# Box sums of the second phase on VectorE instead of GpSimd, in a binarized residual block

## The chip, the cores and the metric

The kernel runs on the 8 cores of one Trainium2 chip. Each core computes 32 of the 256 output channels of the block for all 32 images; the first convolution, all of whose channels the second one needs, is computed in full on every core. The metric is the device time of the slowest core, in microseconds. In the profile PE is TensorE (PEld its weight loads), DVE is VectorE, ACT is ScalarE, POOL is GpSimd, SP is SyncE.

## The reference

The block is two 3x3 convolutions on binarized inputs and weights, each with a batch norm over all images, a residual sum and a two-slope maxout:

```python
def _L0_conv_ref(x, ...):
    a1 = binary_activation(x, alpha_a1, beta_a1)          # alpha * (sign((x - beta) / alpha) + beta)
    out = batchnorm(conv3x3(a1, binarize_weight(w1)), g1, b1)
    out = out + x
    out = maxout(out, pos1, neg1)                         # pos * relu(x) - neg * relu(-x)
    x1 = out
    a2 = binary_activation(out, alpha_a2, beta_a2)
    out = batchnorm(conv3x3(a2, binarize_weight(w2)), g2, b2)
    out = out + x1
    out = maxout(out, pos2, neg2)
    return out
```

x has 32 images of 256 channels of 28 x 28. A binarized weight is sign * alpha + beta, with one alpha and one beta per output channel. So a convolution is that of signs with signs, times alpha, and beside it beta times the sum of the input signs over all channels and the 3x3 window: the box sum.

## The kernel before

The program is written engine by engine; semaphores are the only order between engines, and each engine runs its list in the order written. Images are handled one by one, and box sums in quads of four images (QUAD = 4, QUADS = 8).

The first phase (to about 250 us) makes the first convolution of all images and gathers the statistics of its batch norm. The second phase is a loop over m, written out on each engine with its own body. It finishes image m of the first block and, some images later, does the second convolution of a quad. In it g is (m - 6) // 4 and step is (m - 6) % 4, and image 4g + 3 has had its signs taken when step 0 of g begins.

VectorE in iteration m: `larger_sign(m - 3)` (L947, the maximum of two sets of signs; both inputs in SBUF), `normalize(m, 0)` and `normalize(m, 1)` (L941, the lower and the upper half of an image's channels, from PSUM), and by step: at step 0 `own_branch` (L953) and `own_maxout` (L957) on the core's own channels; at step 1 `copy_channel_sums2(g)` (L968, from PSUM into `sums`); at step 2 `copy_z2(g - 1)` (L962, two copies of the second convolution's output from PSUM); at step 3 `statistics2(g - 1)` (L987, two).

GpSimd in iteration m: `add_input(m)` adds the input image to the lower half in `late` (L1156), released by `normalize(m, 0)`; at step 3 it adds the upper half as well (L1160, in the image with `upper_by_pool`). At steps 1 to 3 it also makes a third each of the box sums of quad g, as long as g < 7: `box_sums(8 + g, step - 1)`, five TENSOR_TENSOR instructions: two for the vertical sum (`vert`, L1137 and L1139), two for the horizontal one (`hor` L1144, `sums` L1145), and one into `box` (L1148). For the last quad, g = 7, VectorE makes them, in `last_box_sums`.

TensorE in iteration m: `finish_spread(m, 0)` and `finish_spread(m, 1)` (L462), which put the box term of the first convolution into the two PSUM banks that `normalize` reads. Ahead of the second of them, except at step 3, stands `finish_input(m)`: four fp32 matmuls (L511) that add the upper half of the input image there; it waits for `normalize(m - 1, 1)`. Between them come `channel_sums` (L449), the second convolution `products2` (L539) in pieces, and `spread2(g - 1)` (L550) at step 1, which adds the box term of quad g - 1 and so waits for `box`.

ScalarE in iteration m: `signs2(m)`, four ACTIVATE (L702, L704), released by the sums in `late`, and by `larger_sign(m - 2)`, which frees the tile of the second set of signs.

The box sums of the first phase, also five instructions on GpSimd per quad, are made by the same `box_sums` and stay where they are.

Of the kernel before, what the change touches and what calls it, by code (L numbers as in the profile page):

```python
# [16 lines left out]
IMAGES, CHANNELS, SIDE = 32, 256, 28  # L17
# [7 lines left out]
QUAD = 128 // OWN  # L25
QUADS = IMAGES // QUAD


PAD_ROWS, PAD_COLS, COL0 = SIDE + 2, SIDE + 2, 2
PLANE = PAD_ROWS * PAD_COLS  # L30
SLOT = HALVES * PLANE + 4
SUMS, BAND = (ROWS + 2) * PAD_COLS, ROWS * PAD_COLS
# [12 lines left out]
START = 6  # L45
# [28 lines left out]
def binary_resnet_block(nc, x, w1, w2, params, ident16, rows16, const32, out):  # L74
# [5 lines left out]
    with ctx:  # L80
        def sb(name, shape, dt):
            return ctx.enter_context(nc.sbuf_tensor(name, shape, dt))

        def sem(name):
            return ctx.enter_context(nc.semaphore(name))
# [10 lines left out]
        box = sb("box", [128, QUADS, TILE], fp16)  # L96
# [3 lines left out]
        sums = sb("sums", [128, SUMS], fp16)  # L100
        vert = sb("vert", [128, BAND + 4], fp16)
        hor = sb("hor", [128, ROWS, SIDE], fp16)
        masks = sb("masks", [128, ROWS, SIDE], fp16)
# [79 lines left out]
        def band(flat, start):  # L183

            return flat[:, start:start + BAND].rearrange("p (r c) -> p r c", c=PAD_COLS)[:, :, 0:SIDE]
# [15 lines left out]
        right_sums = sums[:, 0:TILE].rearrange("p (r c) -> p r c", c=SIDE)  # L201
# [8 lines left out]
        rc = "p (r c) -> p r c"  # L210
# [64 lines left out]
        chan_copied = sem("chan_copied")  # L275
        pool_step = sem("pool_step")
        row_step = sem("row_step")
        box_ready = sem("box_ready")
# [3 lines left out]
        fin_term = sem("fin_term")  # L282
# [514 lines left out]
        def _(dve):  # L797
            ts, tt, stt = nc.vector.tensor_scalar, nc.vector.tensor_tensor, nc.vector.scalar_tensor_tensor
# [3 lines left out]
            def link(ins):  # L802

                steps[0] += 1
                ins.then_inc(small_step, 1)
                dve.wait_ge(small_step, steps[0])
# [138 lines left out]
            def larger_sign(m):  # L945
                dve.wait_ge(signs_done, m + 1)
                tt(inner(m), inner(m), other_sign[:, m % 2, :].rearrange("p (o r c) -> p o r c", o=HALVES, c=SIDE),  # L947
                   ALU.max).then_inc(q2_ready, 1)
# [18 lines left out]
                dve.wait_ge(box_ready, QUADS + g)  # L967
                copy(sums[:, :], term[:, 0, 0:SUMS]).then_inc(chan_copied, 1)  # L968

            def last_box_sums():  # L970

                left = COL0 - 1
                dve.wait_ge(chan_copied, 2 * QUADS)
                link(tt(vert[:, 0:BAND], sums[:, 0:BAND], sums[:, PAD_COLS:PAD_COLS + BAND], ALU.add))
                link(tt(vert[:, 0:BAND], vert[:, 0:BAND], sums[:, 2 * PAD_COLS:2 * PAD_COLS + BAND], ALU.add))
                tt(hor[:, :, :], band(vert, left), band(vert, left + 1), ALU.add)
                link(tt(right_sums, band(vert, left + 2), masks[:, :, :], ALU.add))
                tt(box[:, QUADS - 1, :].rearrange(rc, c=SIDE), hor[:, :, :], right_sums, ALU.add).then_inc(box_ready, 1)

            def statistics2(g):  # L980
                if g < QUADS - 1:
# [85 lines left out]
            for m in range(IMAGES + 3 * QUAD):  # L1067
                g, step = (m - START) // QUAD, (m - START) % QUAD
                if 0 <= m - 3 < IMAGES:
                    larger_sign(m - 3)  # L1070
                if m < IMAGES:
                    normalize(m, 0)
                if step == 0 and 0 <= g < QUADS:
                    own_branch(g)
                if step == 1 and 0 <= g < QUADS:
                    copy_channel_sums2(g)
                    if g == QUADS - 1:
                        last_box_sums()
                if step == 2 and 0 <= g - 1 < QUADS - 1:
                    copy_z2(g - 1)  # L1080
                if m < IMAGES:
                    normalize(m, 1)
                if step == 0 and 0 <= g < QUADS:
                    own_maxout(g)
                if step == 3 and 0 <= g - 1 < QUADS:
                    statistics2(g - 1)
            norm_coefficients2()
            ts(diagonal, ident32, scale2, None, ALU.mult).then_inc(diagonal_ready, 1)
            for k in range(QUADS + AHEAD):
                if k < len(ON_VECTOR):  # L1090
                    g = ON_VECTOR[k]
# [3 lines left out]
                if k >= AHEAD:  # L1095
                    g = k - AHEAD
# [5 lines left out]
        @block.gpsimd  # L1102
        def _(pool):
            tt, copy = nc.gpsimd.tensor_tensor, nc.gpsimd.tensor_copy
            steps = [0]

            def link(ins):

                steps[0] += 1
                ins.then_inc(row_step, 1)  # L1110
                pool.wait_ge(row_step, steps[0])


            def rows2():

                pool.wait_ge(values2_ready, 1)
                pool.wait_ge(rows_ready, 1)
                split_parts(boxval2, tapval2.rearrange("p (o t) -> p o t", o=1), 1, copy, tt, link)
                boxes = boxpart[:, 0, :, :].rearrange("p h a -> p (h a)")
                for r in range(2):  # L1120
                    for j in range(QUAD):
                        at = 64 * r + box_row(j)

                        link(copy(D2[OWN * j:OWN * j + OWN, at:at + BOX_ROWS], boxes[OWN * j:OWN * j + OWN, :]))
                for at, lo, hi in mask_rows:
                    last = copy(D2[:, at:at + hi - lo], tappart[:, 0, :, :].rearrange("p a t -> p (a t)")[:, lo:hi])
                last.then_inc(rows_ready, 1)

            def box_sums(k, part=None):

                g, step, left = k % QUADS, 3 * k, COL0 - 1
                if part in (None, 0):
                    pool.wait_ge(chan_copied, k + 1)
                    if k >= QUADS:

                        pool.wait_ge(fin_term, 2 * QUAD * (k - QUADS + 1))
                    tt(vert[:, 0:BAND], sums[:, 0:BAND], sums[:, PAD_COLS:PAD_COLS + BAND], ALU.add).then_inc(pool_step, 1)  # L1137
                    pool.wait_ge(pool_step, step + 1)
                    tt(vert[:, 0:BAND], vert[:, 0:BAND], sums[:, 2 * PAD_COLS:2 * PAD_COLS + BAND],  # L1139
                       ALU.add).then_inc(pool_step, 1)  # L1140
                    pool.wait_ge(pool_step, step + 2)
                if part in (None, 1):

                    tt(hor[:, :, :], band(vert, left), band(vert, left + 1), ALU.add)  # L1144
                    tt(right_sums, band(vert, left + 2), masks[:, :, :], ALU.add).then_inc(pool_step, 1)  # L1145
                    pool.wait_ge(pool_step, step + 3)
                if part in (None, 2):
                    tt(box[:, g, :].rearrange(rc, c=SIDE), hor[:, :, :], right_sums, ALU.add).then_inc(box_ready, 1)  # L1148

                    pool.wait_ge(box_ready, k + 1)  # L1150

            def add_input(m):
                slot = m % V_SLOTS
                pool.wait_ge(half_loaded[0][m % X_SLOTS], 16 * (m // X_SLOTS + 1))
                pool.wait_ge(fin_used, 2 * m + 1)
                tt(late[:, slot, 0, :], late[:, slot, 0, :], xs[:, m % X_SLOTS, 0, :], ALU.add).then_inc(x_added, 1)  # L1156
                if upper_by_pool(m):
                    pool.wait_ge(half_loaded[1][m % X_SLOTS], 16 * (m // X_SLOTS + 1))
                    pool.wait_ge(fin_used, 2 * m + 2)
                    tt(late[:, slot, 1, :], late[:, slot, 1, :], xs[:, m % X_SLOTS, 1, :], ALU.add).then_inc(upper_added, 1)  # L1160

            for s in range(Q_SLOTS):
                nc.gpsimd.memset(q[:, s, :].bitcast(fp32), 0.0).then_inc(zeroed, 1)
            nc.gpsimd.memset(vert[:, :].bitcast(fp32), 0.0).then_inc(zeroed, 1)
            pool.wait_ge(zeroed, Q_SLOTS + 1)
            pool.wait_ge(masks_loaded, 16)
            for g in range(QUADS):
                box_sums(g)
                if g == 1:
                    rows2()  # L1170

            pool.wait_ge(group_done, GROUPS * IMAGES)
            nc.gpsimd.memset(D_flat[1], 0.0).then_inc(cleared, 1)
            for m in range(IMAGES + 3 * QUAD):
                g, step = (m - START) // QUAD, (m - START) % QUAD
                if m < IMAGES:
                    add_input(m)
                if step and 0 <= g < QUADS - 1:
                    box_sums(QUADS + g, step - 1)
            pool.wait_ge(final_ready, 1)  # L1180
            for g in LINE_BY_POOL:
                pool.wait_ge(normal_ready, ON_VECTOR.index(g) + 1)
                nc.gpsimd.tensor_scalar(spare(g, 0), z2(g), lin2, linbias2, ALU.mult, ALU.add).then_inc(line_ready, 1)
# [72 lines left out]
```

## Time and profile before

| | |
|---|---|
| time, median of 3 runs | 456.02 us (454.65 to 456.07) |
| the profiled execution's own time | 455.13 us |
| its span on the slowest core, core 0 | 453.3 us (others 449.8 to 450.9) |
| busy over the span | PE 371.0, DVE 411.7, ACT 341.4, POOL 183.1 us |
| chain that ended last, by engine | PE 48%, DVE 22%, POOL 16%, issue 8%, ACT 4% |

The span goes from the first to the last instruction of a core. Busy times are sums of recorded durations; a recorded duration includes what an instruction waits for once it has been issued, so a busy engine is not always one that works. The chain is followed back from the last instruction: at each step to what released it.

### The profile page before, as it was taken

What the parts mean: (1) busy time and instruction counts of PE and PEld (TensorE: products, weight loads), DVE (VectorE), ACT (ScalarE), POOL (GpSimd) and SP (SyncE); (2) the same over time, 40 slices, a digit from 0 to 9 for tenths busy, and PEclk for the clock granted to TensorE, in tenths of its full rate; (3) what the DMA queues carried; (4) which work ended last, traced back from release to release, by engine and by line L of the source; (5) the groups of instructions that cost most, each with busy time, mean ns of one, the idle gap of its engine ahead of it and who ended that gap; (6) DMA issues with size and microseconds to landing.
All of it is one profiled execution on the core that took longest, in us unless ns stands there. A gap on an engine that the chain in (4) does not pass through costs nothing.

```text
span 453.3 us, 7897 instructions; the slowest of 8 cores (449.8 to 453.3 us)
## 1 busy us (share of the span) xinstructions
PE 371.0 (82%) x3025; PEld 182.7 (40%) x3025; DVE 411.7 (91%) x624; ACT 341.4 (75%) x430; POOL 183.1 (40%) x159
## 2 busy tenths in 40 slices
PE   0189699999999999999999647786979777695962
PEld 0055354555555555555555212233433333233531
DVE  6679998989989898998989976899899999999886
ACT  1888778788888787887866548888879778797155
POOL 7002105440040400304022007579979798797222
PEclk9999899999999999999999855699998999999987
DMA  8957242423424324322060006785865757641006
GB/s 208 338 179 257 71 144 72 143 79 135 143 74 140 119 95 143 107 107 73 3 211 1 0 1 176 232 238 157 230 205 161 219 172 205 185 147 28 3 35 248
DMA packets 18277, 62.19 MB, mean 137 GB/s; under 512 B 2624, under 2 KB 3008, under 8 KB 18112
## 3 DMA queue, kind: packets, MB, share of 16 engines
q1 hardware_dynamic: 17664, 61.45, 43.5%
q8 instruction: 24, 0.39, 0.4%
q10 hardware_dynamic: 576, 0.24, 0.3%
q14 instruction: 13, 0.11, 0.1%
HBM read 55.26 MB, written 3.21 MB: 129 GB/s over the span
## 4 chain that ended last, share of the span: by engine, by line
PE 48%; DVE 22%; POOL 16%; issue 8%; ACT 4%; DMA 1%; DVEq 0%; POOLq 0%
PE prod L496 37%; POOL late L1156 5%; DVE late L941 4%; PE term L462 3%; DVE conv L957 3%; PE prod L511 3%; POOL late L1160 3%; DVE q L947 2%; POOL hor L1144 2%; ACT conv L643 2%; POOL vert L1137 2%; POOL box L1148 2%; PE prod L539 2%; DVE late L911 1%; DVE late L896 1%
## 5 line engine op out<-in xcount | busy, mean ns | idle before, releaser
L496 PE MATMUL prod<-q,w1t 128*128 128x392 f16 (+3 forms) x1152 | 204.4, 331 | 0.9 <-ACT w1t L724 0.6
L496 PEld LDWEIGHTS prod<-q,w1t 128*128 128x128 f16 x1152 | 107.5, 98 | 85.1 <-issue 14.3
L1137 POOL TENSOR_TENSOR vert<-sums 128x420 f16<-128x420 f16 x15 | 18.1, 1204 | 179.2 <-ACT sums L682 179.2
L702 ACT ACTIVATE q<-late,small 128x784 f16<-128x784 f32 x64 | 66.2, 1034 | 26.7 <-DVE q L947 21.0
L1156 POOL TENSOR_TENSOR late<-late,xs 128x784 f32<-128x784 f32 x32 | 61.1, 1911 | 43.8 <-DVE late L941 42.4
L670 ACT ACTIVATE late<-prod 128x784 int16<-128x784 f32 x64 | 52.7, 824 | 28.1 <-PE prod L496 28.1
L941 DVE SCALAR_TENSOR_TENSOR late<-conv,small,prod 128x784 f32<-128x784 int16 x64 | 64.4, 1020 | 8.7 <-PE prod L462 8.7
L904 DVE TENSOR_TENSOR conv<-conv,late 128x1568 int16<-128x1568 int16 x64 | 66.6, 1041 | 0.1
L911 DVE SCALAR_TENSOR_TENSOR late<-conv,term 128x784 f32<-128x784 int16 x60 | 57.9, 965 | 9.5 <-PE term L462 7.9
L704 ACT ACTIVATE w1t<-late,small 128x784 f16<-128x784 f32 x64 | 65.7, 1027 | 0.0
L896 DVE SCALAR_TENSOR_TENSOR late<-late,prod 128x784 int16<-128x784 int16 x64 | 61.7, 965 | 3.6 <-ACT late L670 3.6
L675 ACT ACTIVATE late<-late 128x784 f32<-128x784 f32 x64 | 54.4, 850 | 3.6 <-DVE late L911 3.6
L638 ACT ACTIVATE q<-xs,small 128x1568 f16<-128x1568 f32 x32 | 54.0, 1687 | 0.0
L511 PE MATMUL prod<-xs,c 128*128 128x392 f32 x96 | 47.0, 622 | 5.7 <-DVE late L941 5.4
L947 DVE TENSOR_TENSOR q<-q,w1t 128x1568 f16<-128x1568 f16 x32 | 43.1, 1346 | 0.4 <-ACT w1t L704 0.4
L539 PE MATMUL prod<-q,w2t 128*32 128x378 f16 (+3 forms) x792 | 39.7, 340 | 3.2 <-DVE conv L962 3.2
L670 ACT ACTIVATE conv<-prod 128x784 int16<-128x784 f32 x32 | 26.4, 824 | 16.2 <-PE prod L496 16.2
L462 PE MATMUL prod<-box,place 64*128 64x392 f16 x136 | 24.3, 369 | 12.7 <-DVE late L941 11.2
L896 DVE SCALAR_TENSOR_TENSOR conv<-conv,prod 128x784 int16<-128x784 int16 x32 | 30.9, 965 | 0.5 <-ACT conv L670 0.4
L511 PEld LDWEIGHTS prod<-xs,c 128*128 128x128 f32 x96 | 19.5, 226 | 23.2 <-DVE late L941 12.3
L539 PEld LDWEIGHTS prod<-q,w2t 128*32 128x32 f16 x792 | 19.7, 99 | 17.9 <-issue 6.1
L462 PE MATMUL term<-box,place 64*128 64x392 f16 x120 | 20.6, 339 | 3.7 <-DVE late L911 3.7
(166 smaller groups left out, 375.4 us busy)
## 6 DMA issues: line engine op xcount, KB each, us to landing
xs<-x SPq DMA_DIRECT2D x32, 784.0 KB, 4.5
xs<-x SPq DMA_DIRECT2D x64, 392.0 KB, 4.3
conv<-late SPq DMA_DIRECT2D x32, 98.0 KB, 3.9
out<-conv SPq DMA_DIRECT2D x8, 392.0 KB, 2.6
conv<-w SPq DMA_DIRECT2D x6, 384.0 KB, 8.1
conv<-w SPq DMA_DIRECT2D x1, 1152.0 KB, 16.7
c<-const ACTq DMA_DIRECT2D x1, 128.0 KB, 9.4
masks<-rows SPq DMA_DIRECT2D x1, 98.0 KB, 16.2
```

The lines of the kernel that those rows point to most:

```text
L462: last = nc.tensor.matmul(bank[:, r, 0:TILE], place[part, n % QUAD, o, :], box[part, n // QUAD, :], start=start, stop=True)
L496: last = nc.tensor.matmul(prod[:, i, r, 0:TILE].rearrange(rc, c=SIDE)[:, part[0], part[1]], w1c[:, GROUP_CHUNKS * i + c, :], window(n, h, ...
L511: nc.tensor.matmul(prod[:, 1, r, 0:TILE], ident32, xs[:, m % X_SLOTS, 1, TILE * r:TILE * r + TILE], start=True, stop=False)
L539: last = nc.tensor.matmul(z2_bank(g, r)[OWN * j:OWN * j + OWN, 0:TILE].rearrange(rc, c=SIDE)[:, part[0], part[1]], w2t[:, h, tap, :], wind ...
L670: nc.scalar.activation(to.rearrange("p (r c) -> p r c", r=2), prod[:, i, :, 0:TILE], ACT.Copy, scale=1.0 / PACK).then_inc(upper_ready, 1)
L702: nc.scalar.activation(inner(m)[:, o, :, :], late[:, slot, o, :].rearrange(rc, c=SIDE), ACT.Sign, bias=bias_sign[:, o:o + 1], scale=scale_ ...
L704: last = nc.scalar.activation(other_sign[:, m % 2, o * PIX:(o + 1) * PIX], late[:, slot, o, :], ACT.Sign, bias=bias_sign[:, o:o + 1], scal ...
L896: stt(to.rearrange("p (r c) -> p r c", r=2), up.rearrange("p (r c) -> p r c", r=2), -PACK, prod[:, i, :, 0:TILE], ALU.mult, ALU.add).then_ ...
L904: tt(whole, whole, hl[:, n % 2, i - 1, :, :].rearrange("p o f -> p (o f)"), ALU.add).then_inc(ready, 1)
L911: stt(z[:, o, :].rearrange("p (r c) -> p r c", r=2), conv[:, n, o, :].rearrange("p (r c) -> p r c", r=2), 1.0, bank[:, :, 0:TILE], ALU.mul ...
L941: stt(late[:, slot, o, :].rearrange("p (r c) -> p r c", r=2), conv[:, m, o, :].rearrange("p (r c) -> p r c", r=2), scale[:, o:o + 1], prod ...
L1156: tt(late[:, slot, 0, :], late[:, slot, 0, :], xs[:, m % X_SLOTS, 0, :], ALU.add).then_inc(x_added, 1)
```

## The change

In the second phase VectorE makes the box sums of every quad, directly behind its copy of the channel sums at step 1, with the five instructions that it had for the last quad. GpSimd's loop in the second phase keeps the adds alone and ends with the last image; its `box_sums` loses the split into parts.

```diff
-            def last_box_sums():
+            def box_sums2(g):
 
                 left = COL0 - 1
-                dve.wait_ge(chan_copied, 2 * QUADS)
+                dve.wait_ge(chan_copied, QUADS + g + 1)
+                dve.wait_ge(box_ready, QUADS + g)
                 link(tt(vert[:, 0:BAND], sums[:, 0:BAND], sums[:, PAD_COLS:PAD_COLS + BAND], ALU.add))
                 link(tt(vert[:, 0:BAND], vert[:, 0:BAND], sums[:, 2 * PAD_COLS:2 * PAD_COLS + BAND], ALU.add))
                 tt(hor[:, :, :], band(vert, left), band(vert, left + 1), ALU.add)
                 link(tt(right_sums, band(vert, left + 2), masks[:, :, :], ALU.add))
-                tt(box[:, QUADS - 1, :].rearrange(rc, c=SIDE), hor[:, :, :], right_sums, ALU.add).then_inc(box_ready, 1)
+                tt(box[:, g, :].rearrange(rc, c=SIDE), hor[:, :, :], right_sums, ALU.add).then_inc(box_ready, 1)
...
                 if step == 1 and 0 <= g < QUADS:
                     copy_channel_sums2(g)
-                    if g == QUADS - 1:
-                        last_box_sums()
+                    box_sums2(g)
...
-            for m in range(IMAGES + 3 * QUAD):
-                g, step = (m - START) // QUAD, (m - START) % QUAD
-                if m < IMAGES:
-                    add_input(m)
-                if step and 0 <= g < QUADS - 1:
-                    box_sums(QUADS + g, step - 1)
+            for m in range(IMAGES):
+                add_input(m)
```

`link` makes the next VectorE instruction wait for the one before. In `box_sums` on GpSimd, now called for the first phase alone, the argument `part` and the wait for `fin_term` are gone; its five instructions are the same.

VectorE's list from the L947 of step 1 in a later quad, before (L941 is `normalize`, L968 the copy of the channel sums, L962 the copy of z):

```order
L947 TENSOR_TENSOR q<-q,w1t 128x2x28x28
L941 SCALAR_TENSOR_TENSOR late<-conv,small,prod 128x784
L968 CAST sums<-term 128x480
L941 SCALAR_TENSOR_TENSOR late<-conv,small,prod 128x784
L947 TENSOR_TENSOR q<-q,w1t 128x2x28x28
```

And of the change, from the same place:

```order
L947 TENSOR_TENSOR q<-q,w1t 128x2x28x28
L941 SCALAR_TENSOR_TENSOR late<-conv,small,prod 128x784
L968 CAST sums<-term 128x480
L975 TENSOR_TENSOR vert<-sums 128x420
L976 TENSOR_TENSOR vert<-vert,sums 128x420
L977 TENSOR_TENSOR hor<-vert 128x392
L978 TENSOR_TENSOR sums<-vert,masks 128x392
L979 TENSOR_TENSOR box<-hor,sums 128x392
L941 SCALAR_TENSOR_TENSOR late<-conv,small,prod 128x784
L947 TENSOR_TENSOR q<-q,w1t 128x2x28x28
```

The five stand between the copy of the channel sums and the second `normalize` of step 1.

GpSimd's list over one quad of the second phase before, from the adds of steps 0 and 1 (L1156 is the add of a lower half, L1160 that of an upper half):

```order
L1156 TENSOR_TENSOR late<-late,xs 128x784 x2
L1137 TENSOR_TENSOR vert<-sums 128x420
L1139 TENSOR_TENSOR vert<-vert,sums 128x420
L1156 TENSOR_TENSOR late<-late,xs 128x784
L1144 TENSOR_TENSOR hor<-vert 128x392
L1145 TENSOR_TENSOR sums<-vert,masks 128x392
L1156 TENSOR_TENSOR late<-late,xs 128x784
L1160 TENSOR_TENSOR late<-late,xs 128x784
L1148 TENSOR_TENSOR box<-hor,sums 128x392
```

And of the change, from the start of the second phase (the lines of the two adds are now L1148 and L1152):

```order
L1165 MEMSET w1t 128x512
L1148 TENSOR_TENSOR late<-late,xs 128x784 x2
L1152 TENSOR_TENSOR late<-late,xs 128x784
L1148 TENSOR_TENSOR late<-late,xs 128x784 x4
L1152 TENSOR_TENSOR late<-late,xs 128x784
```

Only the adds are left: in a quad the four lower halves, of steps 0 to 3, and then the upper half of step 3.

## Rows read from the trace of the kernel before

**Rows 1.** Table of stages, one quad: length; busy PE, PEld, DVE, ACT, POOL; clock; DMA.
```profile
371.24:390.41 19.17, 14.83 (x192) 6.57 (x192) 19.17 (x20) 15.30 (x17) 16.05 (x10) 1.00 0.66 190
```

**Rows 2.** Timeline of VectorE, one quad from step 1: start, recorded us, engine, line.
```profile
335.50 0.96 DVE L947 TENSOR_TENSOR q<-q,w1t 128x1568 f16<-128x1568 f16 x1
336.39 1.02 DVE L941 SCALAR_TENSOR_TENSOR late<-conv,small,prod 128x784 f32<-128x784 int16 x1
337.33 0.64 DVE L968 CAST sums<-term 128x480 f16<-128x480 f32 x1
...
338.84 1.40 DVE L947 TENSOR_TENSOR q<-q,w1t 128x1568 f16<-128x1568 f16 x1
...
341.10 0.55 DVE L962 COPY conv<-term 128x392 f32<-128x392 f32 x1
...
346.55 1.02 DVE L987 BATCH_NORM_STATS2 zst<-conv 128x6 f32<-128x392 f32 x2
347.49 1.55 DVE L947 TENSOR_TENSOR q<-q,w1t 128x1568 f16<-128x1568 f16 x1
...
349.91 1.28 DVE L953 TENSOR_SCALAR conv<-conv,small 128x784 f32<-128x784 f32 x1
...
352.06 2.68 DVE L957 SCALAR_TENSOR_TENSOR conv<-conv,prm 128x784 f32<-128x784 f32 x1
```

**Rows 3.** Timeline of GpSimd over the same quad.
```profile
337.55 1.86 POOL L1156 TENSOR_TENSOR late<-late,xs 128x784 f32<-128x784 f32 x1 [2.80 <-DVE late L941]
339.37 1.64 POOL L1137 TENSOR_TENSOR vert<-sums 128x420 f16<-128x420 f16 x1
...
346.35 1.86 POOL L1156 TENSOR_TENSOR late<-late,xs 128x784 f32<-128x784 f32 x1
348.18 2.59 POOL L1160 TENSOR_TENSOR late<-late,xs 128x784 f32<-128x784 f32 x1
...
352.07 1.85 POOL L1156 TENSOR_TENSOR late<-late,xs 128x784 f32<-128x784 f32 x1
```

**Rows 4.** Timeline of VectorE, last quad: first box sum instruction, and the one behind the fifth.
```profile
424.72 0.38 DVE L974 TENSOR_TENSOR vert<-sums 128x420 f16<-128x420 f16 x1
...
426.52 1.03 DVE L962 COPY conv<-prod 128x392 f32<-128x392 f32 x2
```

**Rows 5.** Timeline of TensorE in one quad, from step 2; in brackets idle before, and releaser.
```profile
356.90 0.82 PE L539 MATMUL prod<-q,w2t 128*32 128x351 f16 x16
358.18 1.55 PE L511 MATMUL prod<-xs,c 128*128 128x392 f32 x4 [0.46 <-DVE late L941]
359.67 0.34 PE L462 MATMUL prod<-box,place 64*128 64x392 f16 x2
...
362.78 0.34 PE L462 MATMUL prod<-box,place 64*128 64x392 f16 x2
```

**Rows 6.** Timeline of TensorE around the two longest idle times of the second phase.
```profile
315.77 0.51 PE L550 MATMUL prod<-box,place 64*128 64x392 f16 x2 [3.46 <-POOL box L1148]
316.21 2.89 PE L511 MATMUL prod<-xs,c 128*128 128x392 f32 x4
319.03 0.34 PE L462 MATMUL prod<-box,place 64*128 64x392 f16 x2
...
417.91 4.74 PE L539 MATMUL prod<-q,w2t 128*32 128x392 f16 x72 [3.19 <-DVE conv L962]
```

**Rows 7.** Table of stages behind those idle times; the clock stands before the last two.
```profile
317.00:318.00 1.00, 1.00 (x3) 0.66 (x2) 1.00 (x2) 1.00 (x2) 1.00 (x1) 0.50 1.08 282
418.00:419.00 1.00, 1.00 (x16) 0.49 (x20) 1.00 (x1) 1.00 (x3) 0.92 (x2) 0.50 0.00 0
```

**Rows 8.** Timeline of VectorE behind the spread at 319.03.
```profile
319.42 1.03 DVE L941 SCALAR_TENSOR_TENSOR late<-conv,small,prod 128x784 f32<-128x784 int16 x1 [1.36 <-PE prod L462]
```

**Rows 9.** Timeline of VectorE: the L947 of step 1 in quads 0 and 6.
```profile
298.43 0.96 DVE L947 TENSOR_TENSOR q<-q,w1t 128x1568 f16<-128x1568 f16 x1
412.18 0.97 DVE L947 TENSOR_TENSOR q<-q,w1t 128x1568 f16<-128x1568 f16 x1
```

More of the change, by code:

```diff
@@ L1127, in rows2, with box_sums @@
                 last.then_inc(rows_ready, 1)
[L1129 to L1150, printed above, removed]
+            def box_sums(k):
+                step, left = 3 * k, COL0 - 1
+                pool.wait_ge(chan_copied, k + 1)
+                tt(vert[:, 0:BAND], sums[:, 0:BAND], sums[:, PAD_COLS:PAD_COLS + BAND], ALU.add).then_inc(pool_step, 1)
+                pool.wait_ge(pool_step, step + 1)
+                tt(vert[:, 0:BAND], vert[:, 0:BAND], sums[:, 2 * PAD_COLS:2 * PAD_COLS + BAND],
+                   ALU.add).then_inc(pool_step, 1)
+                pool.wait_ge(pool_step, step + 2)
+                tt(hor[:, :, :], band(vert, left), band(vert, left + 1), ALU.add)
+                tt(right_sums, band(vert, left + 2), masks[:, :, :], ALU.add).then_inc(pool_step, 1)
+                pool.wait_ge(pool_step, step + 3)
+                tt(box[:, k, :].rearrange(rc, c=SIDE), hor[:, :, :], right_sums, ALU.add).then_inc(box_ready, 1)
+                pool.wait_ge(box_ready, k + 1)
             def add_input(m):
```

## The prediction

> **What bounds the kernel now.** I read the table of stages first, then the timelines of VectorE and GpSimd over one quad, then TensorE's.
>
> In the second phase the program repeats itself every 19.17 us, once per quad of images, and in such a quad VectorE is busy for all 19.17 us, against 14.83 for TensorE, 15.30 for ScalarE and 16.05 for GpSimd [rows 1]. So what counts is VectorE's list of instructions, and how long each really takes.
>
> The timelines show that part of this "busy" is waiting [rows 2, 3]. L947 at 338.84 took 1.40 us, where the one at 335.50 took 0.96. GpSimd's add (L1156) ran from 337.55 to 339.41; L947 ended 0.83 later, at 340.24. The same holds for L953 (it ended at 351.19, 0.42 behind the end of L1160 at 350.77) and for L957 (it ended at 354.74, 0.82 behind the add that ended at 353.92). It works the other way round too: L1160, issued at 348.18, ended 1.73 behind the end of L947 at 349.04, and L1137, issued at 339.37, ended 0.77 behind that at 340.24. So these VectorE instructions, whose tensors all lie in SBUF, and GpSimd's adds exclude each other for whole instructions. Whoever started first finishes; when both wait, VectorE, which asked earlier, goes next (L947 at 347.49 ahead of L1160). Those that read PSUM (L941, L968, L962) and the statistics (L987) don't take part: L968 at 337.33 and L987 at 346.55 go on while an add starts or runs.
>
> An instruction's successor starts some 0.07 before its recorded end. Without waits a quad is 8 x 0.94 (L941), 4 x 0.89 (L947), 0.57 (L968), 1.0 (two L962), 0.94 (two L987), 0.48 (L953) and 0.88 (L957; both as behind a wait, with 0.13 for the head that a wait hides, less 0.07): 14.9 us. The other 4.3 are waits for GpSimd.
>
> **The change, part by part.** GpSimd loses five instructions a quad for quads 0 to 6: of its 16.05 us, the five adds take 4 x 1.86 + 2.59 = 10.0, so 6.0 go [rows 1, 3]. VectorE gets five, between L968 and the second L941 of step 1. Quad 7 has them on VectorE already: from the first of them to the instruction behind the last it took 426.52 - 424.72 = 1.80 us, with GpSimd at rest [rows 4].
>
> The Trainium skill (VectorE: DVE Perf Modes, section on the TRN2 errata) gives 58 cycles and one per two 16-bit elements, at 0.96 GHz: an estimate of 1.36 us for the five, and by it the sum would be 7 x 0.44 = 3.1 us lower. The measured 1.80 stands, since three of the five wait for the one before.
>
> The new VectorE wait for box_ready costs nothing, since VectorE itself counted it up a quad before; the wait for the copy lies inside what follows. TensorE's wait for GpSimd's box ends, since the box is now ready a good half quad before its use. ScalarE needs 15.30 / 4 = 3.8 us an image and, in the times below, has over 6 from each release to the L947 that needs it. The x loads hang on the adds, which come no later against their use three images on.
>
> What remains is the meeting of VectorE and GpSimd. I go through a quad from the L947 of step 1 (t = 0), each start worked out from the rows.
> Step 1: L941 at 0.89, L968 at 1.83. The add starts 1.16 behind the start of that L941 (336.39 to 337.55), so it runs from 2.05 to 3.91. The first vert addition is ready at 2.5 and has both inputs in SBUF, as L947 has: it waits until 3.91 and ends 0.25 later (0.38, less the 0.13 by which L947 is shorter behind a wait). With the other four (1.80 - 0.38) the second L941 starts at 5.58 instead of 2.40.
> Step 2: L947 6.52, L941 7.41, copies 8.35, L941 9.36; add 8.57 to 10.43.
> Step 3: L947 10.30, held until 10.43, at nearly no cost; L941 11.19 and 12.13, statistics 13.07; add 12.35 to 14.21, with L1160 queued behind.
> Step 0: L947 14.01, held until 14.21, ends at 15.04; L1160 ends 1.73 later, at 16.77. L941 14.97. L953, at 15.91, waits for 16.77 and ends at 17.19; the next add ends at 18.92. L941 17.12; L957, at 18.06, waits for 18.92 and ends at 19.76. The next L947 starts at 19.68.
> So a quad takes **19.68 instead of 19.17**: 1.8 of work is added, about 1.3 of waits saved.
>
> Next, TensorE. Its fp32 matmuls of step 2 (L511) are released by the second L941 of step 1, which now ends at 6.60 instead of 3.4. Before them it had a spread and the 16 matmuls of 0.82 [rows 5], released by the L941 that ends at 1.91, and is done at about 3.1. Idle for 3.6 us, then. The rows show what followed the two longest idle times of the loop, 3.46 us before 315.77 and 3.19 before 417.91 [rows 6]: the granted clock was 0.50, that is 1.2 GHz, in 317 to 318 and in 418 to 419 [rows 7], and L511 took 2.89 for 1.55. Full clock: from the start of L511 it is 1.49 to its spread and 4.60 to that of step 3 [rows 5], and VectorE can start 0.39 behind a spread's start (319.03 to 319.42) [rows 6, 8]. That is 6.69 + 1.49 + 0.39 = 8.57 and 11.68, ahead of the L941 at 9.36 and 12.13: no cost. At half clock the spread comes 2.82 behind (316.21 to 319.03), so 1.33 later, and the two L941 can't start before 9.90 and 13.02. Step 3 then runs: add 12.89 to 14.75, statistics 13.96, L947 ready at 14.90. L1160 has started at 14.75 and holds it until 16.60; the next L941 starts at 17.34, L953 slips in at 18.28 just ahead of the add, that add ends at 20.56, L957 at 21.38: **21.3 a quad**. Where the half clock sets in earlier and costs TensorE only 0.95, the same steps give 20.9. I take 21.1.
>
> Quad 0 has no copies and no statistics (nothing precedes it). Gone through in the same way, its L947 waits for the adds in their place: 19.7, or 20.2 at half clock.
>
> **The sum.** From the L947 of step 1 in quad 0 to that in quad 6 it is 298.43 to 412.18, 113.75 us [rows 9]. At full clock six quads make 118.1: +4.3. At half clock 20.2 + 5 x 21.1 = 125.7: +12.0. Behind it, TensorE's last chain (L539) is released by the copy of z, 417.91 - 412.18 = 5.73 behind that L947 [rows 6, 9]. Now the copies start at 7.41 and TensorE at 8.50: +2.8. In all +7.1 or +14.8, against the profiled execution's own 455.13: 462.2 or 469.9. I expect one quad of six to keep the clock (-1.4): 468.5. The median of the runs is 0.9 above the profiled execution, so 469.
>
> **The rivals.** *Full clock*: the idle 3.6 us don't bring the half clock, or not in time. For: two cases are few, and a fall that comes late costs little. Against: both brought it within the next two microseconds. 462.2 and 0.9: 463.
>
> *The vert addition doesn't wait*: 16-bit, flat and short, it might run beside the add. Then step 1 ends 1.27 earlier, a quad takes 18.4, TensorE idles 2.3 us only, and the sum is 6 x 18.41 - 113.75 = -3.3 and +1.5 at the end: 454, faster by 0.4%. With a wait of w in each of seven quads it is -1.8 + 7w, so this side is decided below w = 0.26. Against it: L947 is 16-bit too and waited. The Trainium skill (SBUF — State Buffer, section Who interferes with whom) has a VectorE instruction with two SBUF inputs blocked by a GpSimd one that reads SBUF, whichever came second; by it this rival falls.
>
> *GpSimd out of the way*: with 6 us less to do it might no longer meet VectorE at all. Then a quad is 14.9 + 1.8 = 16.7, and 113.75 becomes 100.2: about 442, whatever the end does. Against: the five adds stay, each released by a L941 that is followed within 2 us by something they exclude. The Trainium skill (Perfetto Trace Analysis, section Optimizing GPSIMD Operations) says to prefer other engines; the trace bears it out for an instruction (L1137 1.64, on VectorE 0.38), not for the engine that is full.
>
> *No change*: waits saved and work added cancel (19.68 against 19.17 is close), with full clock and an end that is hidden: 456.
>
> **How the numbers follow.** Half clock in most quads 0.58, full clock 0.25, some other slower course 0.05; vert without a wait 0.05, GpSimd out of the way 0.03, no change 0.04. This kernel can be told from itself by about 0.3%, 1.4 us. So faster 0.08, same 0.04, slower 0.88. The range goes from 460 (full clock, with what the replay may miss) to 474: six quads of 21.3 and the first 20.2 give +15.7, and a longer half clock in the last chain 1.7 more, on the median's footing.
>
> **What would show it.** In the profile after: seven first vert additions of about 1.6 us instead of 0.38, the other four at 0.36 to 0.38; L947 of step 2 at 0.96; quads of 20.9 to 21.3, or 19.7 where the clock holds; TensorE idle for 3.6 us ahead of L511 in step 2, then 2.8 instead of 1.5 for it; VectorE waiting for TensorE at L941 in steps 2 and 3, which it doesn't now; L947 of step 0 at about 2.5 us; no wait of TensorE for the box. The prediction is wrong if vert runs beside the add, or if L953 and L957 find GpSimd at rest.

## The result and the profile after

The changed kernel took **472.25 us** (median of 4 runs, 471.76 to 474.12), and the kernel before 455.33 (4 runs on the same chip, 453.59 to 456.07). The ratio is 1.0385, with a 95% interval from 1.0341 to 1.0428: slower by 3.85%. Ratios here compare executions at the usual clock; in the experiments a few executions, with one die at a lower granted clock and 3 to 8% longer, are left out of the ratios but not of the medians. The forecast was 469.0 with a range of 460 to 474. The profiled execution took 474.12 us, its span is 472.1, and the granted clock of its cores 0.913 to 0.930 on average, where before it was 0.938 to 0.945.

The page of the profile after, its first lines and two groups of instructions (busy time, mean ns of one, idle time ahead of them and what ended it):

```profile
span 472.1 us, 7898 instructions; the slowest of 8 cores (466.6 to 472.1 us)
PE 380.2 (81%) x3025; PEld 185.4 (39%) x3025; DVE 416.5 (88%) x659; ACT 341.8 (72%) x430; POOL 137.0 (29%) x124
L941 DVE SCALAR_TENSOR_TENSOR late<-conv,small,prod 128x784 f32<-128x784 int16 x64 | 65.1, 1024 | 16.3 <-PE prod L462 16.3
L511 PE MATMUL prod<-xs,c 128*128 128x392 f32 x96 | 52.2, 681 | 29.1 <-DVE late L941 29.1
```

GpSimd lost 46 us (183.1 before), yet VectorE's busy time rose only from 411.7 to 416.5, for seven times five new instructions: some of its waits for GpSimd went. So of the 18.8 us by which the span grew, only 4.8 are busy time of VectorE; the rest is idle time of it. Two idle times stand out. TensorE's ahead of L511 rose from 5.7 to 29.1 us, and VectorE's ahead of L941 from 8.7 to 16.3. TensorE's own busy time rose by 9 us for the same 3025 matmuls: it ran longer at the lower clock.

VectorE's timeline over one quad, from the L947 of step 1 to the next, beside [rows 2]; a bracket holds idle time and its releaser:

```profile
340.13 0.96 DVE L947 TENSOR_TENSOR q<-q,w1t 128x1568 f16<-128x1568 f16 x1
...
342.63 1.64 DVE L975 TENSOR_TENSOR vert<-sums 128x420 f16<-128x420 f16 x1
...
345.69 1.02 DVE L941 SCALAR_TENSOR_TENSOR late<-conv,small,prod 128x784 f32<-128x784 int16 x1
346.63 0.97 DVE L947 TENSOR_TENSOR q<-q,w1t 128x1568 f16<-128x1568 f16 x1
...
350.24 1.03 DVE L941 SCALAR_TENSOR_TENSOR late<-conv,small,prod 128x784 f32<-128x784 int16 x1 [0.76 <-PE prod L462]
...
352.73 1.03 DVE L941 SCALAR_TENSOR_TENSOR late<-conv,small,prod 128x784 f32<-128x784 int16 x1 [0.57 <-PE prod L462]
354.44 1.03 DVE L941 SCALAR_TENSOR_TENSOR late<-conv,small,prod 128x784 f32<-128x784 int16 x1 [0.69 <-PE prod L462]
...
356.34 2.07 DVE L947 TENSOR_TENSOR q<-q,w1t 128x1568 f16<-128x1568 f16 x1
...
362.36 0.96 DVE L947 TENSOR_TENSOR q<-q,w1t 128x1568 f16<-128x1568 f16 x1
```

The first vert addition, 0.38 us long with GpSimd at rest [rows 4], takes 1.64. The second L941 of step 1 starts 5.56 behind the quad's first row, where before it started 2.40 behind it. L947 of step 2 meets nothing any more (0.97). Then three L941 wait for TensorE, 2.0 us in all, and this quad is 362.36 - 340.13 = 22.23 us long.

GpSimd over the same quad, beside [rows 3]:

```profile
342.18 1.86 POOL L1148 TENSOR_TENSOR late<-late,xs 128x784 f32<-128x784 f32 x1 [2.80 <-DVE late L941]
...
355.73 1.85 POOL L1152 TENSOR_TENSOR late<-late,xs 128x784 f32<-128x784 f32 x1
```

The add of step 1 ends at 342.18 + 1.86 = 344.04, and the vert addition at 344.27, 0.23 later: it was held by that add. The add of the upper half, 355.73 to 357.58, holds the L947 of 356.34 in the same way (it ends 0.83 behind).

TensorE, beside [rows 5, 6]: one row of the quad before, three of that quad, and its last chain:

```profile
328.56 1.19 PE L539 MATMUL term<-q,w2t 128*32 128x378 f16 x24
...
346.81 2.95 PE L511 MATMUL prod<-xs,c 128*128 128x392 f32 x4 [3.63 <-DVE late L941]
349.69 0.51 PE L462 MATMUL prod<-box,place 64*128 64x392 f16 x2
350.13 2.15 PE L539 MATMUL prod<-q,w2t 128*32 128x378 f16 x24
...
435.75 5.78 PE L539 MATMUL prod<-q,w2t 128*32 128x392 f16 x72 [5.04 <-DVE conv L962]
```

The table of stages for it (length; busy PE, PEld, DVE, ACT, POOL; clock; DMA), beside [rows 1, 7]:

```profile
345.00:347.00 2.00, 0.19 (x1) 0.22 (x2) 1.97 (x5) 0.01 (x1) 0.00 (x0) 0.67 0.82 242
347.00:350.00 3.00, 3.00 (x6) 1.06 (x6) 2.48 (x4) 2.32 (x3) 1.32 (x1) 0.50 0.04 12
350.00:353.00 3.00, 3.00 (x40) 1.16 (x42) 2.19 (x3) 2.27 (x3) 0.52 (x1) 0.58 0.59 162
```

TensorE idles for 3.63 us, the clock falls within that time (0.67 in the two microseconds around its end) and stays at 0.50, the level of 1.2 GHz, for three more. So L511 took 2.95 us. And it doesn't end there: the 24 matmuls of L539 behind the next spread took 2.15, where the same 24 took 1.19 in the quad before, in which the clock was back by then. That is why not only the L941 of step 2 but both of step 3 come late.

The answers to [rows 9] are the L947 of step 1 in quads 0, 1 and 6:

```profile
298.11 0.96 DVE L947 TENSOR_TENSOR q<-q,w1t 128x1568 f16<-128x1568 f16 x1
...
318.56 0.97 DVE L947 TENSOR_TENSOR q<-q,w1t 128x1568 f16<-128x1568 f16 x1
...
427.27 0.96 DVE L947 TENSOR_TENSOR q<-q,w1t 128x1568 f16<-128x1568 f16 x1
```

The six quads took 20.45, 21.57, 22.23, 21.15, 21.59 and 22.17 us, 129.16 in all, where they took 113.75 before: +15.4. The last chain starts 435.75 - 427.27 = 8.48 behind the last of these rows, 2.75 more than before [rows 6, 9], and its first 72 matmuls took 5.78 instead of 4.74: about +1.0. The first row is 0.3 earlier than before. 15.4 + 2.75 + 1.0 - 0.3 is the whole difference of the spans, 472.1 - 453.3 = 18.8.

### The profile page after: what moved, and what is told of

Read it like the earlier page. It is cut to its first block, busy times and chain, and to the rows that moved or that the text cites. A ratio compares the mean times of both kernels' runs of the same rounds, so it can differ in the third digit from the quotient of the medians.

```text
span 472.1 us, 7898 instructions; the slowest of 8 cores (466.6 to 472.1 us)
## 1 busy us (share of the span) xinstructions
PE 380.2 (81%) x3025; PEld 185.4 (39%) x3025; DVE 416.5 (88%) x659; ACT 341.8 (72%) x430; POOL 137.0 (29%) x124
## 4 chain that ended last, share of the span: by engine, by line
PE 54%; DVE 30%; issue 6%; DMA 4%; ACT 3%; POOL 1%; SPq 0%; DVEq 0%; POOLq 0%
PE prod L496 36%; DVE late L941 6%; PE prod L511 6%; DVE q L947 5%; PE prod L539 5%; PE term L462 3%; DMA conv<-w 3%; DVE conv L957 2%; DVE vert L975 2%; PE term L539 2%; PE prod L462 2%; DVE late L911 1%; DVE late L896 1%; PE prod L449 1%; DMA xs<-x 1%
## 5 line engine op out<-in xcount | busy, mean ns | idle before, releaser
L1148 POOL TENSOR_TENSOR late<-late,xs 128x784 f32<-128x784 f32 x32 | 61.3, 1915 | 99.5 <-DVE late L941 99.5
L941 DVE SCALAR_TENSOR_TENSOR late<-conv,small,prod 128x784 f32<-128x784 int16 x64 | 65.1, 1024 | 16.3 <-PE prod L462 16.3
L511 PE MATMUL prod<-xs,c 128*128 128x392 f32 x96 | 52.2, 681 | 29.1 <-DVE late L941 29.1
L1133 POOL TENSOR_TENSOR vert<-sums 128x420 f16<-128x420 f16 x8 | 7.2, 905 | 178.9 <-ACT sums L682 178.9
L539 PE MATMUL prod<-q,w2t 128*32 128x378 f16 (+3 forms) x792 | 42.9, 360 | 5.0 <-DVE conv L962 5.0
L511 PEld LDWEIGHTS prod<-xs,c 128*128 128x128 f32 x96 | 21.4, 247 | 49.0 <-DVE late L941 36.2
L947 DVE TENSOR_TENSOR q<-q,w1t 128x1568 f16<-128x1568 f16 x32 | 39.1, 1221 | 1.2 <-ACT w1t L704 1.2
L670 ACT ACTIVATE conv<-prod 128x784 int16<-128x784 f32 x32 | 26.3, 823 | 15.7 <-PE prod L496 15.7
L462 PE MATMUL prod<-box,place 64*128 64x392 f16 x136 | 25.3, 383 | 8.6 <-DVE late L941 7.1
L539 PEld LDWEIGHTS prod<-q,w2t 128*32 128x32 f16 x792 | 20.6, 104 | 21.9 <-issue 8.5
```

The lines of the kernel that those rows point to most:

```text
L462: last = nc.tensor.matmul(bank[:, r, 0:TILE], place[part, n % QUAD, o, :], box[part, n // QUAD, :], start=start, stop=True)
L511: nc.tensor.matmul(prod[:, 1, r, 0:TILE], ident32, xs[:, m % X_SLOTS, 1, TILE * r:TILE * r + TILE], start=True, stop=False)
L539: last = nc.tensor.matmul(z2_bank(g, r)[OWN * j:OWN * j + OWN, 0:TILE].rearrange(rc, c=SIDE)[:, part[0], part[1]], w2t[:, h, tap, :], wind ...
L670: nc.scalar.activation(to.rearrange("p (r c) -> p r c", r=2), prod[:, i, :, 0:TILE], ACT.Copy, scale=1.0 / PACK).then_inc(upper_ready, 1)
L941: stt(late[:, slot, o, :].rearrange("p (r c) -> p r c", r=2), conv[:, m, o, :].rearrange("p (r c) -> p r c", r=2), scale[:, o:o + 1], prod ...
```

## The experiments

The theory: the vert addition is held by GpSimd's add; with the five instructions behind it, that delays the second `normalize` (L941) of step 1; TensorE, which gets its L511 from it, idles so long that the clock falls; and the lower clock, not the added work, is the larger part of the loss. The rivals: the added work alone makes the loss; the wait for GpSimd does; or TensorE's idle time itself does, at any clock. Six kernels tell them apart. They ran beside the kernel before, whose median was 454.19 us with the first, second, third and fourth, and 454.72 with the other two.

**The place alone: the box sums behind the second `normalize` of step 1.** The same five instructions, on the same engine, one place later.

```diff
                 if step == 1 and 0 <= g < QUADS:
                     copy_channel_sums2(g)
-                    box_sums2(g)
...
                 if m < IMAGES:
                     normalize(m, 1)
+                if step == 1 and 0 <= g < QUADS:
+                    box_sums2(g)
```

> The five box-sum instructions stay on VectorE but stand behind the second normalization of step 1 (L941) instead of ahead of it. Mine: vert is still held by the add that runs, now for about 0.5 us instead of 1.3; that normalization ends 3.2 us earlier in the quad, TensorE's idle time ahead of its fp32 matmuls in step 2 falls from 3.6 to about 0.4 us, and the half clock behind it goes. A quad of about 18.7 us (the first one too), the last chain 1.8 us later than in the kernel before: 455 to 459 us. Rival (what VectorE has to do more is what costs, wherever it stands): quads of 21 to 22 us as in the change, 470 to 473 us.

Measured: 454.71 us (12 runs), 1.0001 of the kernel before (0.9984 to 1.0017). VectorE, TensorE, and the table of stages over five quads:

```profile
353.26 0.96 DVE L947 TENSOR_TENSOR q<-q,w1t 128x1568 f16<-128x1568 f16 x1
...
355.66 1.01 DVE L941 SCALAR_TENSOR_TENSOR late<-conv,small,prod 128x784 f32<-128x784 int16 x1
356.60 0.81 DVE L975 TENSOR_TENSOR vert<-sums 128x420 f16<-128x420 f16 x1
...
371.98 0.96 DVE L947 TENSOR_TENSOR q<-q,w1t 128x1568 f16<-128x1568 f16 x1
```

```profile
356.77 1.55 PE L511 MATMUL prod<-xs,c 128*128 128x392 f32 x4 [0.45 <-DVE late L941]
```

```profile
316.00:409.00 93.00, 73.94 (x949) 31.73 (x948) 92.48 (x120) 76.28 (x80) 51.45 (x25) 1.00 0.65 188
```

The second L941 starts 2.40 behind the quad's first row again, TensorE idles for 0.45, the clock is 1.00 throughout, and the quads are 18.72 us: even 0.45 below [rows 1], for the waits that GpSimd no longer causes. The vert addition also waits less (0.81), as part of the add is over by then. The six quads gain 1.45 us; the last chain, whose copies of z still stand behind the five, starts 7.54 behind its L947 instead of 5.73 [rows 6, 9] and gives the gain back. Its first 72 matmuls are 0.93 longer as well (5.67), and on this core the first quad began 1.30 earlier: with these two the terms come to the even spans, 453.2 and 453.3. So the added 1.8 us of work a quad is paid for by the waits that it saves, and the loss of the change comes from what waits behind it.

**More work for TensorE ahead of L511.** The products of step 2 that stood behind L511 come ahead of it: TensorE has longer to do, the delay of VectorE is as it was.

```diff
                 if step == 2 and 0 <= g < QUADS:
-                    products2(g, range(3, 5))
+                    products2(g, range(3, 9))
                 if step == 3 and 0 <= g < QUADS:
-                    products2(g, range(8, 12))
+                    products2(g, range(9, 12))
...
-                if step == 2 and 0 <= g < QUADS:
-                    products2(g, range(5, 8))
```

> The change, with TensorE's list alone reordered: the pieces of the second convolution that stood behind the fp32 matmuls of step 2 (units 5 to 8) now stand ahead of them, in the idle time. VectorE's and GpSimd's lists are those of the change. Mine: the idle time ahead of the fp32 matmuls falls from 3.6 to about 2 us, the clock mostly holds, no L941 waits for TensorE, quads of 19.7 us (20.2 where the clock falls all the same): 461 to 466 us. Rival (the lock and the work of VectorE are the whole loss, the clock none of it): quads and time as in the change, 471 to 474 us.

Measured: 465.49 us (4 runs), 1.0244 of the kernel before (1.0206 to 1.0283). Lines are two lower here: L945 is the L947 of the others, L939 the L941.

```profile
337.11 0.96 DVE L945 TENSOR_TENSOR q<-q,w1t 128x1568 f16<-128x1568 f16 x1
...
347.24 1.03 DVE L939 SCALAR_TENSOR_TENSOR late<-conv,small,prod 128x784 f32<-128x784 int16 x1 [0.76 <-PE prod L462]
...
351.90 1.03 DVE L945 TENSOR_TENSOR q<-q,w1t 128x1568 f16<-128x1568 f16 x1
...
357.55 0.96 DVE L945 TENSOR_TENSOR q<-q,w1t 128x1568 f16<-128x1568 f16 x1
```

```profile
343.81 2.95 PE L511 MATMUL prod<-xs,c 128*128 128x392 f32 x4 [2.31 <-DVE late L939]
```

```profile
344.00:346.00 2.00, 2.00 (x4) 0.95 (x4) 2.00 (x4) 1.32 (x2) 0.32 (x1) 0.50 0.05 14
```

The expectation that the clock would hold missed. 2.31 us of idle time brought the half clock as 3.63 did, in every one of the six quads of the profiled core, and in 25 of 42 on the other seven cores. But it cost less: 20.44 us in this quad. One L939 waits, for 0.76; what the slow products would delay stood ahead of L511 now, and the L945 of step 0 is hardly held by GpSimd (1.03 where L947 took 2.07). So the same fall of the clock can cost little or much, by what runs while it lasts.

**No box sums at all.** This kernel leaves the box sums of the second phase out: the call, the wait of the copy for them, and TensorE waits for the copy in their place. It prices the work for either engine.

```diff
-                pe.wait_ge(box_ready, QUADS + g + 1)
+                pe.wait_ge(chan_copied, QUADS + g + 1)
...
-                dve.wait_ge(box_ready, QUADS + g)
...
-                    box_sums2(g)
```

> The second phase leaves out the box sums on every engine (the second convolution then uses those of the first phase, so its output differs); the channel sums are still copied. This gives the floor: VectorE without the box sums and without GpSimd's. Mine: going through the quad in the same way gives 16.9 us a quad, about 442 us, since GpSimd's box sums cost VectorE some 2.2 us a quad in waits in the kernel before. Rival (GpSimd's box sums were hidden there): quads of 19.2 and about 455 us.

Measured: 442.28 us in one run.

```profile
332.27 0.96 DVE L947 TENSOR_TENSOR q<-q,w1t 128x1568 f16<-128x1568 f16 x1
...
349.19 0.96 DVE L947 TENSOR_TENSOR q<-q,w1t 128x1568 f16<-128x1568 f16 x1
```

The quad is 16.92 us. GpSimd's box sums thus cost VectorE 19.17 - 16.92 = 2.25 us a quad before, by holding it, and VectorE's own cost it 18.72 - 16.92 = 1.80 where they stand well. By these figures moving them wins 0.45 a quad at best.

**The vert additions with one input in PSUM.** They take their second input from the channel sums in PSUM (`term`), not from the copy; nothing else moves.

```diff
-                copy(sums[:, :], term[:, 0, 0:SUMS]).then_inc(chan_copied, 1)
+                link(copy(sums[:, :], term[:, 0, 0:SUMS]))
...
-                dve.wait_ge(chan_copied, QUADS + g + 1)
-                link(tt(vert[:, 0:BAND], sums[:, 0:BAND], sums[:, PAD_COLS:PAD_COLS + BAND], ALU.add))
-                link(tt(vert[:, 0:BAND], vert[:, 0:BAND], sums[:, 2 * PAD_COLS:2 * PAD_COLS + BAND], ALU.add))
+                link(tt(vert[:, 0:BAND], sums[:, 0:BAND], term[:, 0, PAD_COLS:PAD_COLS + BAND], ALU.add))
+                tt(vert[:, 0:BAND], vert[:, 0:BAND], term[:, 0, 2 * PAD_COLS:2 * PAD_COLS + BAND], ALU.add).then_inc(chan_copied, 1)
+                dve.wait_ge(chan_copied, QUADS + g + 1)
```

> The change, but the two vert additions take one of their inputs from PSUM (the channel sums as TensorE left them) instead of from the copy in SBUF; the bank is released behind the second of them. Mine (the wait comes from two inputs in SBUF): both vert additions take 0.5 to 0.6 us and don't wait, the hor addition behind them waits for the rest of the add, some 0.2 us; the second normalization of step 1 starts 0.7 us earlier, TensorE idles 2.8 us instead of 3.6, and a quad takes 18.9 us at full clock or 20.3 at half: 457 to 466 us. Rival (anything of VectorE that touches SBUF waits there): vert takes 1.6 us again and the time stays at 471 to 475 us.

Measured: 463.79 us (4 runs), 1.0201 of the kernel before (1.0171 to 1.0231). VectorE (two additions, and the copy of the channel sums in two quads), TensorE, and the table of stages:

```profile
341.62 0.59 DVE L974 TENSOR_TENSOR vert<-sums,term 128x420 f16<-128x420 f16 x1
342.25 0.59 DVE L975 TENSOR_TENSOR vert<-vert,term 128x420 f16<-128x420 f16 x1
...
361.05 0.64 DVE L968 CAST sums<-term 128x480 f16<-128x480 f32 x1
...
379.89 0.64 DVE L968 CAST sums<-term 128x480 f16<-128x480 f32 x1
```

```profile
365.07 1.55 PE L511 MATMUL prod<-xs,c 128*128 128x392 f32 x4 [2.80 <-DVE late L941]
...
383.93 2.95 PE L511 MATMUL prod<-xs,c 128*128 128x392 f32 x4 [2.80 <-DVE late L941]
```

```profile
347.00:348.00 1.00, 1.00 (x16) 0.50 (x20) 1.00 (x3) 1.00 (x2) 1.00 (x1) 0.50 0.00 0
...
365.00:367.00 2.00, 1.93 (x10) 0.90 (x14) 2.00 (x3) 1.06 (x2) 0.06 (x1) 1.00 0.44 166
384.00:387.00 3.00, 3.00 (x6) 1.18 (x6) 2.60 (x4) 2.20 (x3) 1.20 (x1) 0.50 0.27 98
```

The additions run beside the add: 0.59 and 0.59, with no wait, against 1.64 for the first alone. That they waited because both inputs lay in SBUF is shown by it. The Trainium skill (SBUF — State Buffer, section Who interferes with whom) states the same: a VectorE instruction with two inputs in SBUF contends with a GpSimd instruction that reads SBUF, one with at most one such input doesn't, outside the modes in which VectorE uses two ports; the 1.64 and the 0.59 here agree with it. L953, which has one tensor as input, was held before all the same (1.28 [rows 2], 0.62 in the change), so a single input in SBUF does not always keep an instruction out of the wait; no run here shows what sets L953 apart. Taking the wait away wins 8.5 us (472.25 to 463.79) and still leaves a loss: TensorE idles for 2.80 us, and the clock falls in five of six quads of the profiled core (36 of 42 on the others). In one of the five it fell only behind L511 (0.50 from 347 to 348), and that quad took 20.10. The two rows of L511 are one quad apart, with the same idle time; one found the full clock (the quad from 361.05 to 379.89 took 18.84 us) and one the half.

**Other matmuls in the idle time.** The change as it is, with 20 matmuls on TensorE, whose output nothing reads, behind the products of step 2. The vert addition's wait, the added work and the late L941 all stay; only the idle time goes.

```diff
                     products2(g, range(3, 5))
+                if step == 2 and 0 <= g and m < IMAGES:
+                    pe.wait_ge(chan_copied, QUADS + g + 1)
+                    for _ in range(20):
+                        nc.tensor.matmul(term[:, 0, 0:TILE], ident, masks[:, :, :].rearrange("p a b -> p (a b)"),
+                                         start=True, stop=True)
```

> The change, with 20 matmuls of no use (128 x 392, into the free bank of the channel sums, once VectorE has copied it) put into TensorE's idle time ahead of the fp32 matmuls of step 2. TensorE has more to do, VectorE and GpSimd have exactly the lists of the change. Mine (the half clock behind the idle time is the larger part of the loss): the clock holds, no L941 of steps 2 and 3 waits for TensorE, L947 of step 0 is held for 0.1 us only, every quad takes 19.7 us: 460 to 464 us. Rival (the clock is a symptom; the loss is VectorE's work and the lock): quads of 21 to 22 us, 470 to 475 us, or more, by the work added.

Measured: 461.34 us (4 runs), 1.0151 of the kernel before (1.0127 to 1.0175). Lines are five higher.

```profile
338.89 1.64 DVE L980 TENSOR_TENSOR vert<-sums 128x420 f16<-128x420 f16 x1
...
358.56 1.64 DVE L980 TENSOR_TENSOR vert<-sums 128x420 f16<-128x420 f16 x1
```

```profile
339.37 3.49 PE L602 MATMUL term<-masks,c 128*128 128x392 f16 x20
343.07 1.56 PE L511 MATMUL prod<-xs,c 128*128 128x392 f32 x4 [0.21 <-DVE late L946]
```

```profile
319.00:416.00 97.00, 88.83 (x1042) 41.44 (x1044) 96.31 (x120) 75.10 (x79) 51.25 (x25) 1.00 0.62 176
```

This parts the loss in two. With the clock at 1.00 over five quads, each quad takes 19.67 us, no L946 in them waits for TensorE, and the kernel loses 1.5%, some 6.9 us (4.3 in six quads of +0.7, and 2.8 for the last chain, which is as late as in the change; on this core its slower matmuls, +1.0, and a first quad 1.4 earlier nearly cancel). The half clock in the quads makes the other 2.3%, some 10.6 us. That the late `normalize` by itself delays TensorE so far that VectorE waits for it is thereby excluded: here it is just as late.

**The best place, and the upper half on TensorE.** The box sums behind the second `normalize`, and the upper half of step 3 added by TensorE like those of the other steps, so that L1152 is gone.

```diff
         def upper_by_pool(m):
-            return (m - START) % QUAD == QUAD - 1
+            return False
```

> The box sums on VectorE behind the second normalization of step 1, and GpSimd's add of the upper half at step 3 moved to TensorE, where the other steps have theirs: one GpSimd add fewer per quad for VectorE to meet, four fp32 matmuls more on TensorE. Mine: L953, held for 0.8 us before, takes 0.6 us; L957 still meets the add of step 0; a quad takes 18.0 us, or 18.6 if TensorE is late for the second normalization of step 3: 450 to 454 us. Rival (the wait only moves on to the next pair, or TensorE becomes the bound): 18.7 us a quad or more, 454.5 to 460 us.

Measured: 453.61 us (12 runs), 0.9977 of the kernel before (0.9961 to 0.9992).

```profile
344.77 1.03 DVE L941 SCALAR_TENSOR_TENSOR late<-conv,small,prod 128x784 f32<-128x784 int16 x1 [0.23 <-PE prod L462]
...
348.48 0.62 DVE L953 TENSOR_SCALAR conv<-conv,small 128x784 f32<-128x784 f32 x1
...
351.58 0.96 DVE L947 TENSOR_TENSOR q<-q,w1t 128x1568 f16<-128x1568 f16 x1
...
369.89 0.96 DVE L947 TENSOR_TENSOR q<-q,w1t 128x1568 f16<-128x1568 f16 x1
```

The quads are 18.31 us; L953 no longer waits (0.62 for 1.28 [rows 2]), and a wait of 0.23 for TensorE has come instead. This is the fastest complete kernel of the study, by a margin of 0.2% that its interval just bears out.

## Why the prediction was right or wrong

**The bound and the lock: right.** The replay of VectorE's list gave the quad instruction by instruction. The vert addition was to be held to 3.91 and took 1.64 us; the second L941 was to start at 5.58 and did at 5.56; the full-clock quad was to take 19.68 and took 19.67, where other matmuls kept the clock up. The rival without a wait was worked out at 18.4; with one input in PSUM, the full-clock quad took 18.84, which is the same with two additions that are 0.21 longer each.

**TensorE's idle time and the fall of the clock: right.** 3.6 us ahead of L511 were forecast and 3.63 came, with the half clock behind it. The rival *Full clock*, 463, was near what the kernel with the filled idle time took, 461.34: its sum stands, its condition didn't hold. Had the move brought only its work and the waits that it saves, the time would have been the kernel's before, as the box sums behind the second L941 show.

**The last chain's start: right.** TensorE was to start 8.50 behind the L947 and did at 8.48.

**The price of the half clock: too small.** This is the step that missed. The forecast gave the six quads 12.0 us at half clock, less 1.4 for one that would keep it: +10.6. They took +15.4. No quad kept the clock, on the profiled core or on any other; that is 1.4. The rest is the quad at half clock, for which the replay had 21.3 and I took 21.1, drawn down by a case of 20.9. Three things stand in the rows instead. The spread behind L511 ran at the lower level too (0.51 for 0.34), so that the second L941 of step 2 started at 10.11, not 9.90: the two quads in which the clock came back right behind it took 21.57 and 21.59. In two more (22.23, 22.17) the slow stretch went on through the 24 matmuls of L539, 2.15 for 1.19, and the two L941 of step 3 started at 12.60 and 14.31. For the first of them the forecast names 11.19, at full clock, and its own steps give 11.73 behind a start of 9.90; for the second it has 13.02. Only one quad, in which the clock fell later (L511 took 2.44), was near the value taken: 21.15. The mean of the five is 21.74, and 5 x 0.64 = 3.2 us; quad 0 adds 0.25 (20.45 for 20.2).

**The last chain's length: left out of the sum.** Its 72 matmuls took 5.78 us for 4.74, after 5.04 us of idle time instead of 3.19. The range had 1.7 us for it, the sum nothing.

In all the profiled execution lost 19.0 us (474.12 against 455.13), where 13.4 was forecast. Of the 5.6 missing, 4.8 are in the quads and 1.0 in the last chain; the rest is the start, 0.3 earlier, and rounding. The median came out nearer to the forecast, 472.25 against 469.0, since the profiled execution was the slowest of its four here, where the forecast put the median 0.9 above it. That is luck: with the forecast's own 0.9 the median would have been 475. For the quads and the start of the last chain the upper end of the range had 15.7 us (the first quad at 20.2 and five, not six, at 21.3), and 18.2 came.

**A smaller reading.** The 1.64 us of L1137, held against VectorE's 0.38, contains a wait for L947, as the forecast itself says ahead of it. Where that addition met nothing it took 0.91 on GpSimd: still longer, by less.

**What the rows of before could tell.** The rows that were picked showed two falls of the clock, and in the one ahead of L511 the spread behind it took 0.34 again [rows 6]: the slow stretch ended there. One such case gave the price of all. The trace of before has a third fall, in the quad of [rows 2], that the forecast left out (TensorE, and the table of stages):

```profile
339.01 2.62 PE L511 MATMUL prod<-xs,c 128*128 128x392 f32 x4 [0.45 <-DVE late L941]
```

```profile
340.00:341.00 1.00, 1.00 (x3) 0.34 (x1) 1.00 (x2) 1.00 (x2) 1.00 (x1) 0.50 0.40 72
```

Ahead of this one TensorE had idled for 0.45 us, and for 1.39 some 1.5 us before. The slow stretch outlasted L511: the spread behind took 0.51 and the 24 matmuls of L539 behind that 1.54 for 1.19. So the trace of before already showed a spread at the lower level and a stretch that reaches further than L511. The quad took 19.17 all the same (335.50 to 354.67), as no L941 in it waited for TensorE. The longer stretch was held for possible in the last chain alone, where the range had room for it, and there it came too.

Two things stay open. Why the slow stretch outlasted L511 in some quads and not in others, with 3.63 us of idle time ahead of it each time, no run separates; nor what besides the length of that one idle time decides whether the clock falls, since of quads with the same 2.80 or 2.31 us some kept it and some did not. And a kernel that also fills the idle time ahead of the last chain wasn't tried.

## What to carry to other kernels

When work moves onto the engine that sets the pace, look at what stands behind it in that engine's list and which other engine is released by it: one place later, the same five instructions cost nothing instead of 3.85%. Where the new order leaves TensorE idle in each round, as here for 2.3 to 3.6 us, count the lower clock as part of the price, look through the whole trace for falls that are there already, and give the price a range: the same idle time of 3.63 us cost quads from 21.15 to 22.23 us here, by when the clock fell and how long it stayed down. Where VectorE must run beside GpSimd, an input in PSUM instead of SBUF can free it from the wait, at 0.2 us for an instruction of 420 elements here.

## What the runs showed of the hardware that was not expected

The clock fell after idle times shorter than the two that the forecast had picked. Counted over the six quads of all eight cores, it fell in 48 of 48 quads with 3.63 us ahead of L511 (the change), in 41 of 48 with 2.80 (an input in PSUM) and in 31 of 48 with 2.31 (more work ahead), and in none with 0.45 (the box sums behind the second `normalize`) or 0.21 (the filled idle time). Of the kernel with 2.31 us, the profiled core, which is the slowest, shows it in six of six. One idle time does not decide it alone: in the kernel before the clock also fell at least once on each core in quads 1 to 5, where no idle time of TensorE was longer than 1.47 us.

In the quad shown of the change the clock fell within the idle time (0.67 for the stretch from 345 to 347), so that the first matmul behind was slow from its start.
